# AdaLN block with a decay recurrence and a feed-forward: another order and form of the prologue's loads and modulation

**Profile.** One profiled execution on the slowest core, in us unless ns is written; L12 is line 12 of the kernel. 1 busy time (PEld: TensorE's weight loads), 2 busy tenths in 40 slices (PEclk: granted clock), 3 DMA queues, 4 the chain that ended last, 5 costly groups with the idle time before them and its releaser, 6 DMA issues.

```text
span 2646.7 us, 35312 instructions
## 1 busy us (share of the span) xinstructions
PE 2630.5 (99%) x11544; PEld 2161.0 (82%) x11544; DVE 1800.5 (68%) x2862; ACT 1118.2 (42%) x1823; POOL 738.6 (28%) x676
## 2 busy tenths in 40 slices
PE   8999999999999999999999999999999999999999
PEld 5878888888888888888888888888888888888887
DVE  7999999998999999989754445443644454445542
ACT  6766777777677777766311111111111111111111
POOL 1333112333321133321422222222222222223222
PEclk9999999999999999999999999999999999999999
DMA  5121221111122132134312121202120221122110
GB/s 196 25 52 48 52 49 34 40 47 40 48 51 52 34 46 52 40 99 128 92 48 63 16 63 48 63 16 63 51 60 16 63 56 54 21 58 61 49 32 17
DMA packets 321573, 141.90 MB, mean 54 GB/s; under 512 B 268800, under 2 KB 268928, under 8 KB 321536
## 3 DMA queue, kind: packets, MB, share of 16 engines
q1 hardware_dynamic: 321536, 141.46, 20.5%
HBM read 75.34 MB, written 33.57 MB: 41 GB/s over the span
## 4 chain that ended last, share of the span: by engine, by line
PE 93%; DVE 4%; issue 1%; ACT 1%; DMA 0%; POOLq 0%; POOL 0%; DVEq 0%; ACTq 0%; SPq 0%
PE ps L67 31%; PE ps L69 31%; PE ps L68 31%; DVE mixed_in L1104 1%; DVE w_lo L1109 1%; PE ps L568 0%; DVE x2t L1143 0%; DVE w_lo L1124 0%; ACT w_hi L682 0%; DVE gates L1157 0%; DVE w_lo L152 0%; DVE x2t L1129 0%; DVE g_sum L1174 0%; ACT w_hi L146 0%; ACT mixed_in L674 0%
## 5 line engine op out<-in xcount | busy, mean ns | idle before, releaser
L1985 POOL TENSOR_TENSOR hid_lo<-hid,hid_hi 128x512 fp32r<-128x512 f32 x256 | 379.7, 1483 | 975.1 <-DVE hid_hi L1908 975.0
L1831 ACT ACTIVATE hid<-ps,b 128x512 f32<-128x512 f32 x256 | 176.2, 688 | 1037.9 <-PE ps L69 1037.9
L67 PE MATMUL ps<-w_hi 128*128 128x512 f32 x1520 | 592.7, 390 | 4.0 <-DVE w_lo L1109 2.0
L1908 DVE CAST hid_hi<-hid 128x512 fp32r<-128x512 f32 x256 | 111.2, 434 | 706.5 <-PE ps L69 608.7
L69 PE MATMUL ps<-w_hi,w_lo 128*128 128x512 f32 x1520 | 591.5, 389 | 0.0
L68 PE MATMUL ps<-w_lo,w_hi 128*128 128x512 f32 x1520 | 591.5, 389 | 0.0
L67 PE MATMUL ps<-w_hi,hid_hi 128*128 128x512 f32 x1024 | 398.7, 389 | 0.7 <-POOL hid_lo L1985 0.6
L68 PE MATMUL ps<-w_lo,hid_hi 128*128 128x512 f32 x1024 | 398.4, 389 | 0.0
L69 PE MATMUL ps<-w_hi,hid_lo 128*128 128x512 f32 x1024 | 398.4, 389 | 0.0
L67 PE MATMUL ps<-h_hi,w_hi 128*128 128x512 f32 x1024 | 398.3, 389 | 0.0
L68 PE MATMUL ps<-h_lo,w_hi 128*128 128x512 f32 x1024 | 398.3, 389 | 0.0
(11 more groups left out here) (135 smaller groups left out, 3403.1 us busy)
## 6 DMA issues: line engine op xcount, KB each, us to landing
x2t<-in_x SPq DMA_DIRECT2D x31, 1024.0 KB, 5.3
o<-o_stage SPq DMA_DIRECT2D x64, 256.0 KB, 2.0
x2t<-turned SPq DMA_DIRECT2D x240, 64.0 KB, 2.3
xn<-o SPq DMA_DIRECT2D x15, 1024.0 KB, 6.1
xn<-hT SPq DMA_DIRECT2D x240, 64.0 KB, 2.3
out<-x2t SPq DMA_DIRECT2D x15, 1024.0 KB, 7.9
w_raw<-in_W SPq DMA_DIRECT2D x8, 1024.0 KB, 5.8
part_tile<-in_wmod_t SPq DMA_DIRECT2D x16, 256.0 KB, 2.6
```

The source lines that it names most:

```text
L67: pe.matmul(acc, a_hi, b_hi, start=first, stop=False)
L1831: act.activation(hid[:, j % 2], up_bank[j % 2], ACT.Relu, bias=b1[:, j:j + 1])\
L1908: dve.tensor_copy(hid_hi[:, j % 2], hid[:, j % 2]).then_inc(hid_hi_set, 1)
L1985: pool.tensor_tensor(hid_lo[:, j % 2], hid[:, j % 2], hid_hi[:, j % 2].bitcast(F32), ALU.subtract).then_inc(hid_lo_set, 1)
```

**Starting point.**

| what | value |
| --- | --- |
| time, median of 3 runs | 2649.53 us (2648.88 to 2649.54) |
| profiled execution, its own time | 2648.47 us |
| its span | 2646.7 us |
| TensorE matmul busy | 2630.5 us (99%), 11544 instructions |
| VectorE busy | 1800.5 us (68%) |
| ScalarE busy | 1118.2 us (42%) |
| GpSimd busy | 738.6 us (28%) |

**Computes.**

```python
x = L0_attn_x                                     # (2, 4096, 512), float32
mod = (_silu(L0_c) @ L0_wmod).reshape(L0_c.shape[0], 6, 1, -1)   # c: (2, 512), wmod: (512, 3072)
sa, ca, ga, sb, cb, gb = (mod[:, 0], mod[:, 1], mod[:, 2], mod[:, 3], mod[:, 4], mod[:, 5])
h = _layernorm(x, axis=-1) * (1 + ca) + sa
x = x + ga * attention(h)
h = _layernorm(x, axis=-1) * (1 + cb) + sb
x = x + gb * (relu(h @ W1 + b1) @ W2 + b2)
...
def attention(x):                                 # six projections of 512 x 512
    prev = jnp.concatenate([jnp.zeros_like(x[:, :1]), x[:, :-1]], axis=1)
    lin = lambda mix, W: (x + (prev - x) * mix) @ W.T
    r = sigmoid(lin(x_r, W_r)); decay = exp(-softplus(lin(x_w, W_w)))
    k = tanh(lin(x_k, W_k)); v = lin(x_v, W_v)
    alpha = sigmoid(lin(x_a, W_a)); g = sigmoid(lin(x_g, W_g))
    # state = state * decay + alpha * k * v over time; mixed = r * state
    # group norm of mixed over 16 groups, times g, times W_out, plus b_out
```

**Patch.** The first block of `x` is loaded ahead of `wmod`. The needed part of `wmod` comes in 4 DMAs: half 0 (chunks 0 and 1) of q = 0 and of q = 1, then, after the first quarter of the first weight, half 1. TensorE makes the modulation directly as columns: `wmod` is the stationary operand, 128x128 at a time, and `silu` of 2 columns is the moving one, so the copies of rows and their transposes are gone. Half 0 is made ahead of all 16 transposes of `x`, half 1 behind them and ahead of the first projection. VectorE takes each half out of PSUM, first into `current` and then into `modulation`. ScalarE normalises the last quarter of the first `x` block. The first 4 pieces are made in `g_sig` and no longer in `square`.

```diff
@@ -151,22 +151,6 @@
     engine.wait_ge(hi_set, count)
     engine.tensor_tensor(tile_lo, raw, tile_hi.bitcast(F32), ALU.subtract)\
           .then_inc(ready, 1)
-
-
-def modulation_columns(pe, columns, rows, ident, batches, done):
-
-    for c in range(KC):
-        last = pe.transpose(columns[:, c * batches:(c + 1) * batches], rows[:, c * P:(c + 1) * P],
-                            ident[0:batches, 0:batches])
-    last.then_inc(done, 1)
-
-
-def take_columns(dve, target, columns, q, batches, done):
-
-    got = columns.rearrange("p (c b) -> p c b", b=batches)
-    for b in range(batches):
-        last = dve.tensor_scalar(target[:, b, q, :], got[:, :, b], float(q), None, ALU.add)
-    last.then_inc(done, 1)
 
 
 GATE_STEPS = 5
@@ -275,10 +259,9 @@
     silu_ready = sem("silu_ready")
 
 
-    wmod_part_in = [sem(f"wmod_part_in{k}") for k in range(KC)]
+    wmod_in = [[sem(f"wmod_in{h}{q}") for q in range(2)] for h in range(2)]
     mod_done = sem("mod_done")
-    mod_rows_set = [sem(f"mod_rows_set{q}") for q in range(2)]
-    mod_turned = sem("mod_turned")
+    first_current = sem("first_current")
     mod_set = sem("mod_set")
     c_rows_in = sem("c_rows_in")
     sig_rows_set = sem("sig_rows_set")
@@ -374,7 +357,7 @@
 
     def piece_tile(b, n):
         if isinstance(b, int) and b == 0 and n < KC:
-            return square[:, n]
+            return g_sig[:, n]
         return mixed_in[:, n % F32_RING]
 
     def split_count(b, n):
@@ -386,9 +369,9 @@
         return STEPS * NP * i + STEPS * m + KC + o
 
 
-    mod_rows = [proj_bank(q)[0:batches] for q in range(2)]
-    mod_rows_sb = rows_sb[0:batches]
-    mod_columns = [ps[:, 2 + q, 0:KC * batches] for q in range(2)]
+    HALF = KC // 2
+    mod_columns = [proj_bank(HALF + h)[:, 0:KC * batches]
+                   .rearrange("p (q c b) -> p q c b", q=2, b=batches) for h in range(2)]
     TURN = LATER.index("gate") * KC
 
     def part_of(i):
@@ -439,10 +422,15 @@
             for s in range(SUB):
                 store_o(i - 1, s)
 
-        def load_wmod_part(k):
-            sp.dma_start(wmod_y[:, :, k, :],
-                         wmod_view[:, k, 0:2 * D].rearrange("p (q d) -> p q d", q=2))\
-              .then_inc(wmod_part_in[k], 16)
+        def load_wmod_half(h):
+            cols = D // 2
+            for q in range(2):
+                at = q * D + h * cols
+                sp.dma_start(wmod_y[:, q, :, h * cols:(h + 1) * cols], wmod_view[:, :, at:at + cols])\
+                  .then_inc(wmod_in[h][q], 16)
+
+        def load_first_weight(k):
+            sp.dma_start(w_raw[:, 0, k], w_view[0][:, k]).then_inc(w0_in[k], 16)
 
         def store_gate(row, slot):
             part = gate_cols[:, slot].rearrange("p (c b) -> p c b", b=batches)
@@ -451,16 +439,15 @@
                   .then_inc(gates_out, 16)
 
         sp.dma_start(cT[:], cT_in).then_inc(c_in, 16)
-        for k in range(2):
-            load_wmod_part(k)
         for s in range(SUB):
             sp.dma_start(xt[:, s], x_view[s]).then_inc(x0_in[s] if s < SUB - 1 else x_in, 16)
-        for k in range(2, KC):
-            load_wmod_part(k)
+        load_wmod_half(0)
         sp.dma_start(ident[:], identity).then_inc(ident_in, 16)
         sp.dma_start(mix[:], mixes).then_inc(mix_in, 16)
-        for k in range(KC):
-            sp.dma_start(w_raw[:, 0, k], w_view[0][:, k]).then_inc(w0_in[k], 16)
+        load_first_weight(0)
+        load_wmod_half(1)
+        for k in range(1, KC):
+            load_first_weight(k)
         for m in range(1, V_AT + 1):
             load_weight(m)
         for tile, source in [(gn_wb, gn), (keep, keep_in), (b1, b1_in), (bias, b_out)]:
@@ -561,18 +548,15 @@
             else:
                 wait(pe, act_out, (PIECES - KC) * i + n + 1 - (KC if m > V_AT else 0))
 
-        def modulate_first():
-            for k in range(KC):
-                pe.wait_ge(wmod_part_in[k], 16)
-                for q in (1, 0):
-                    last = pe.matmul(mod_rows[q], silu[:, k, :], wmod_y[:, q, k, :],
-                                     start=k == 0, stop=k == KC - 1)
-                    if k == KC - 1:
-                        last.then_inc(mod_done, 1)
-
-        def turn_modulation(q):
-            pe.wait_ge(mod_rows_set[q], 1)
-            modulation_columns(pe, mod_columns[q], mod_rows_sb[:, q], ident, batches, mod_turned)
+        def modulate_first(h):
+            for q in range(2):
+                pe.wait_ge(wmod_in[h][q], 16)
+                for c in range(HALF):
+                    at = (h * HALF + c) * P
+                    for k in range(KC):
+                        last = pe.matmul(mod_columns[h][:, q, c], wmod_y[:, q, k, at:at + P],
+                                         silu[:, k, :], start=k == 0, stop=k == KC - 1)
+            last.then_inc(mod_done, 1)
 
         def project(i, m, k, between={}):
 
@@ -599,6 +583,8 @@
             pe.wait_ge(w0_in[k], 16)
             pe.wait_ge(mix_ready, k + 1)
             for o in range(KC):
+                if k == 0 and o == KC - 1:
+                    pe.wait_ge(mod_set, 2)
                 last = pe.matmul(proj_bank(o), w_raw[:, 0, k, o * P:(o + 1) * P],
                                  piece_tile(0, k), start=k == 0, stop=k == KC - 1)
                 if k == KC - 1 or o == KC - 1:
@@ -645,13 +631,11 @@
                 project(i, NP - 1, k)
 
         pe.wait_ge(silu_ready, 1)
-        modulate_first()
+        modulate_first(0)
         pe.wait_ge(ident_in, 16)
-        transpose_x(0)
-        turn_modulation(1)
-        turn_modulation(0)
-        for c in range(1, KC):
+        for c in range(KC):
             transpose_x(c)
+        modulate_first(1)
         first_body()
         with pe.Fori(1, blocks - 1) as i:
             body(i)
@@ -722,20 +706,17 @@
                 act.wait_ge(proj_step, STEPS)
             weight_hi(act, w0_in[KC - 1] if m == 0 else w_in[m], w_raw[:, m], w_hi[:, m], w_hi_set)
 
-        def first_scale_out():
-
-            act.wait_ge(mod_done, 1)
-            act.activation(mod_rows_sb[:, 1, :], mod_rows[1], ACT.Copy).then_inc(mod_rows_set[1], 1)
-
         def sig_rows():
 
-            act.wait_ge(mod_turned, 2)
             act.wait_ge(c_rows_in, 16)
             act.activation(rows_sb[:], o_stage[:], ACT.Sigmoid).then_inc(sig_rows_set, 1)
 
         def modulated(b, chunks):
 
-            act.wait_ge(current_set, 2 * b + 1)
+            if isinstance(b, int) and b == 0:
+                act.wait_ge(first_current, 1 if chunks[-1] < HALF else 2)
+            else:
+                act.wait_ge(current_set, 2 * b)
             wait(act, mix_ready, PIECES * b)
             if 0 in chunks and not (isinstance(b, int) and b == 0):
                 act.activation(hT[:, :, 0:1], hT[:, :, TOK:TOK + 1], ACT.Copy,
@@ -915,9 +896,9 @@
 
         act.wait_ge(c_in, 16)
         act.activation(sig[:], cT[:], ACT.Sigmoid).then_inc(sig_ready, 1)
-        first_scale_out()
+        act.wait_ge(const_set, 5)
+        layer_norm(0, SUB - 1)
         act.wait_ge(mix_in, 16)
-        act.wait_ge(const_set, 5)
         for c in range(KC):
             modulated(0, (c,))
             scale_prev(0, c)
@@ -1016,15 +997,18 @@
             weight_lo(dve, w_hi_set, m if m > 0 else NP + 1, w_raw[:, m], w_hi[:, m], w_lo[:, m],
                       w_ready[m])
 
-        def first_shift_out():
-            dve.wait_ge(mod_done, 2)
-            dve.tensor_copy(mod_rows_sb[:, 0, :], mod_rows[0]).then_inc(mod_rows_set[0], 1)
-
-        def take_modulation():
-            for n, q in enumerate((1, 0)):
-                dve.wait_ge(mod_turned, n + 1)
-                take_columns(dve, modulation[:, 0], mod_columns[q], q, batches, mod_set)
-            dve.wait_ge(mod_set, 2)
+        def take_modulation(h):
+            dve.wait_ge(mod_done, h + 1)
+            chunks = slice(h * HALF, (h + 1) * HALF)
+            for q in range(2):
+                last = dve.tensor_scalar(current[:, q, chunks], mod_columns[h][:, q, :, 0],
+                                         float(q), None, ALU.add)
+            last.then_inc(first_current, 1)
+            for b in range(batches):
+                for q in range(2):
+                    last = dve.tensor_scalar(modulation[:, 0, b, q, chunks],
+                                             mod_columns[h][:, q, :, b], float(q), None, ALU.add)
+            last.then_inc(mod_set, 1)
 
         def sum_part(i, n, b):
 
@@ -1065,10 +1049,6 @@
             dve.wait_ge(part_summed, batches * PARTS)
             gate_of("gate", 2, GATE_STEPS)
 
-        def set_first_current():
-            dve.tensor_scalar(current[:], modulation[:, 0, 0], 1.0, None, ALU.mult)\
-               .then_inc(current_set, 1)
-
         def layer_norm_stats(b, s):
             dve.bn_stats(stats[:, s, :], xt[:, s, :]).then_inc(ln_stats, 1)
 
@@ -1085,7 +1065,7 @@
         def layer_norm(b):
 
             dve.wait_ge(ln_rstd, 2 * b + 1)
-            for s in range(SUB):
```

(7 more changed lines are left out.)

**Effect.** New time over old: 1.003, so close to no change.

The kernel after takes 2657.8 us (median of 9 runs, 2653.53 to 2659.03), the kernel before 2648.84 us (9 runs); the ratio of the times is 1.003, with a 95% interval of 1.0021 to 1.0038. It is slower by about 9 us. Seven of the nine runs lie between 2657.1 and 2659.0 us, and two at 2653.5 and 2654.0 us; the profiled execution is one of the seven, with a span of 2655.8 us beside 2646.7 us before.

The account below looks back on a forecast made before the run. TensorE was taken to bound the kernel, its matmuls filling all but about 16 us. An earlier start of the chain of pieces and fewer later waits summed to 0 to 2.5 us gained, likeliest 1.3: 2648.2 us, range 2645.8 to 2651.3 us.

Parts of the forecast that it names:

- The start of the first projection: End of the prologue on TensorE: estimated at 18 to 20 us, about where it was (19.21 us).
- the forecast gain of 1.3 us: Whole kernel: likeliest gain within 0 to 2.5 us, giving 2648.2 us.
- The first ScalarE output: Prologue: at 16.67 us before, it could come 2 to 3 us earlier.
- The first half of the argument: Prologue: with x loaded ahead, the normalised block is there about 3 us earlier than 14.77 us.
- The second weight as ScalarE's limit: Split ahead of chunks 2 and 3: weight lands at about 17.3 us as before, so ScalarE gains some 2 us at most.
- A part of TensorE's later 2.0 us of waits for VectorE: Later waits for the low halves, 2.0 us: a part was to go with the head start.
- The strongest way to the other side: Prologue: two-column weight passes may leave TensorE slow, projection 3 us late, 2652 us; slower by over 0.2% given 0.03.
- at most a few microseconds: Whole kernel: work behind the first projection's start is unchanged, so the time moves only by what that start moves.

**Why the prediction was wrong.**

**The main cause.** The modulation in column form has a stationary operand of 128x128 and 2 moving columns, in 64 passes (a pass is a weight load and the matmul behind it). In these runs TensorE starts at half pace, and these passes neither brought it to full pace nor held it there. So half 0 of the modulation (6.8 us), the 16 transposes (3.4 us), half 1 (6.7 us) and the first 6 us of the first projection ran at half pace. The second projection started at 41.88 us and not at 32.62 us, 9.3 us later, which is the whole of the loss. With the same 64 passes given 128 moving columns (and four short copies of `silu` on VectorE to fill them), the kernel took 2649.56 us beside 2649.35 us of the kernel before, and not 2657.8 us. The order of the loads is the smaller part: with half 0 of `wmod` again ahead of `x`, the changed kernel still took 2656.01 us.

**The start of the first projection, forecast at 18 to 20 us.** This is the step that failed. It started at 25.45 us, from 19.21 us before. The estimate had no term of its own for the 64 passes of the modulation. They took 0.21 us each and 13.5 us together. At full pace such a pass takes 0.11 us: with wide matmuls of zeros ahead and 128 moving columns the projection started at 17.03 us. There the kernel took 2648.17 us, 1.2 us less than the kernel before and not clear of noise, beside the forecast gain of 1.3 us. So the failed term is the time of TensorE's passes, by their pace.

**The first ScalarE output, forecast 2 to 3 us earlier.** It came at 16.53 us, from 16.67 us before. The first half of the argument held: the four quarters of `x` were normalised by 11.0 us and not 14.6 us, 3.6 us earlier. But the transposes and the output need half 0 ahead of them in TensorE's order, and that ended at 15.3 us. What was brought forward was not what came last. With only the loads of `x` put first in the kernel before, the time was 2651.72 us, 2.9 us slower: `wmod` lands 3.15 us later, and the modulation was already the last to arrive.

**The second weight as ScalarE's limit, landing at about 17.3 us.** It was right in kind and about 1 us early. By the profiles the transfer was issued at 9.18 us before and 9.23 us after and took 9.1 and 9.4 us, so it landed at some 18.3 and 18.6 us. In the kernel after it had no effect, since ScalarE came to it at 19.40 us. ScalarE did wait for it wherever it came earlier: 0.29 us in the kernel with 128 moving columns, 1.69 us with five matmuls of zeros ahead, and 2.79 us with both. In the last, a projection 2.2 us earlier than before gave 1.2 us, because ScalarE began to split that weight at 18.17 us and not 19.53 us, only 1.36 us earlier.

**A part of TensorE's later 2.0 us of waits for VectorE, forecast to go.** It stayed at 2.0 us in the kernel after. A head start doesn't remove it either: with both edits, where the projection started 2.2 us earlier than before, it was 2.2 us.

**The strongest way to the other side: the weight passes don't bring TensorE to full pace, 2652 us.** The mechanism was the right one, mis-sized and given too small a chance (0.03 for slower by over 0.2%). It let the projection start 3 us late; the projection started 6.2 us late and then ran 3.0 us longer, since it had to bring TensorE to full pace itself. With the terms at half pace (6.8 + 3.4 + 6.7 us from 8.5 us on) the sum is 25.4 us, where it was measured. The bound "at most a few microseconds" rested on where the first projection starts and on the waits of the kernel before, and a change that makes TensorE's own work slower isn't bounded by its waits.

The Trainium skill, page "TensorE: Matmul & The Clock Gate", section "What's actually happening", says that the throttled state is the default and that activity releases it. The runs agree for the 128-column passes, behind which the transposes took 0.109 us each. The 2-column passes kept TensorE busy by the profile from 8.50 us on and did not release it: the transposes behind them took 0.215 us each, and the measurement decides. The Trainium skill, the same page, section "LDWEIGHTS (loading the stationary operand)", puts the time of a weight load at its columns over 1.2; for 128 columns that is an estimate of 107 ns. The measured pass of 0.11 us at full pace agrees; at half pace it was 0.21 us, and the measurement decides.

One thing stays open: two of nine runs of the kernel after were some 4 us shorter than the rest. Their mean granted clock is 0.999 beside 1.000 in the others, which would fit a TensorE that rose early and fell again, as it did with the zeros ahead (0.997). Neither left a trace here, so this isn't shown.

**What to carry to other kernels.**

In these runs a pass with a 128x128 stationary operand took about as long with 2 moving columns as with 128 (0.11 us at full pace, some 0.2 us at half), so the moving columns don't set its length; the weight load is what both forms share. A run of such passes with 2 columns left TensorE at half pace while the profile showed it busy; price such passes at half pace, and the work right behind them too. Before turning a product around to save copies and transposes, ask what else the wide form did: here the row products with 512 columns raised the clock while loads were under way anyway. Where the narrow form is wanted, try repeating the moving operand to the width that the weight load hides: here 128 columns made the passes no longer on TensorE, took 0.63 us of copies on an otherwise waiting VectorE, and gave back all of the loss (2649.56 us beside 2649.35 us). It won nothing over the row form either.

**What was not expected of the hardware.**

- Full pace was lost while TensorE worked without a gap. In the changed kernel with five wide matmuls of zeros ahead, the granted clock went from 1.00 (2.4 GHz) to 0.50 (1.2 GHz) between 10.9 and 11.9 us, in a stretch that held nothing but 2-column passes back to back. They had started at 8.87 us, behind a pause of 1.17 us. No run has such passes at full pace without a pause ahead, so the share of the pause isn't shown; in the kernel before, a pause of 1.74 us ahead of the first projection was not followed by a fall, as the projection's weight loads lie 0.43 us apart from its start.
- A longer pause was followed by the same: in the kernel before with two wide matmuls of zeros ahead of it, TensorE stood still from 9.1 to 11.26 us, and the granted clock was 0.55 from 12.2 to 15.5 us, though all its matmuls were wide.
- The granted clock in the profile read 1.00 in stretches that ran at half pace from the start of the execution. Half 1 of the modulation took 6.69 us in both cases, under "1.00" in the kernel after and under "0.50" in the one with five matmuls of zeros ahead, which had been at full pace first. Until its first change within the execution the column didn't show the level in these traces; the duration of a known instruction did.
